# A four-bit feed-forward layer whose gate and up products run on unscaled codes, with the scales applied to partial sums

**Profiler page.** How to read it: one execution, slowest core, us unless ns; L and a number is a source line. 1 busy time by engine, 2 the same in 40 slices (tenths; PEclk the granted TensorE clock), 3 DMA queues, 4 the chain that set the end, 5 groups by cost and what they waited for, 6 DMA issues and landing times. The chain is left out here.

```text
span 3755.3 us, 70754 instructions
## 1 busy us (share of the span) xinstructions
PE 3175.1 (85%) x28608; PEld 1800.4 (48%) x28608; DVE 2142.1 (57%) x4148; ACT 1131.8 (30%) x2102; POOL 924.2 (25%) x716
## 2 busy tenths in 40 slices
PE   4899989999898629999977787788778679999998
PEld 2566767667677404444433343334333334444443
DVE  5555654755643377888875656666665564322332
ACT  3234233232330134333324233323422332222221
POOL 0121111211211107777750111111011042111111
PEclk9899889899997659999988898889889889999999
DMA  2000110110000060000000000000000050000000
GB/s 84 13 13 2 36 35 2 35 35 2 24 19 8 23 235 1 0 0 0 0 20 1 1 2 1 1 1 1 1 1 1 4 121 27 11 11 11 11 11 23
DMA packets 40853, 78.02 MB, mean 21 GB/s; under 512 B 4104, under 2 KB 8968, under 8 KB 40584
## 3 DMA queue, kind: packets, MB, share of 16 engines
q1 hardware_dynamic: 40584, 74.06, 6.1%
HBM read 57.27 MB, written 16.78 MB: 20 GB/s over the span
## 5 line engine op out<-in xcount | busy, mean ns | idle before, releaser
L2596 DVE SCALAR_TENSOR_TENSOR fp_h<-fp_up,fp_silu 128x512 f32<-128x512 f32 x88 | 60.9, 692 | 396.1 <-issue 196.3
L2210 DVE TENSOR_REDUCE ra_mx<-ra_s 128x1 f32<-128x128 f32 (+3 forms) x512 | 227.1, 485 | 99.4 <-PE ra_s L1959 93.9
L2100 ACT ACTIVATE ra_prob<-ra_t 128x512 f32<-128x512 f32 (+3 forms) x512 | 196.7, 439 | 149.6 <-PE ra_t L1984 145.6
L2552 POOL TENSOR_TENSOR fp_h_lo<-fp_h,fp_h_hi 128x512 f16<-128x512 f32 x88 | 109.3, 1242 | 516.7 <-ACT fp_h_hi L2528 516.7
L1186 DVE SCALAR_TENSOR_TENSOR da_acc<-da_b,da_taps,da_acc 128x511 f32<-128x511 f32 (+2 forms) x216 | 160.4, 745 | 115.6 <-ACT da_acc L905 110.0
L1608 PE MATMUL tf_y<-tf_w,tf_h_hi 128*128 128x512 bf16 x512 | 195.1, 381 | 32.0 <-DVE tf_h_lo L1731 31.9
L1956 PE MATMUL ra_s<-ra_kT,ra_qT 64*128 64x128 f16 (+3 forms) x512 | 92.8, 359 | 137.8 <-DVE ra_mx L2210 127.1
L1686 POOL TENSOR_TENSOR tf_sq<-tf_h 128x512 f32<-128x512 f32 x120 | 178.1, 1484 | 84.4 <-DVE tf_h L1726 83.3
L1629 PE MATMUL tf_z<-tf_xT_hi,tf_w 128*128 128x512 f16 x512 | 195.9, 383 | 1.4 <-DVE tf_xT_lo L231 1.4
L1630 PE MATMUL tf_z<-tf_xT_lo,tf_w 128*128 128x512 f16 x512 | 195.6, 382 | 0.0
L1609 PE MATMUL tf_y<-tf_w,tf_h_lo 128*128 128x512 bf16 x512 | 194.6, 380 | 0.0
(11 more groups left out here) (377 smaller groups left out, 8242.2 us busy)
## 6 DMA issues: line engine op xcount, KB each, us to landing
fp_words<-fp_words SPq DMA_DIRECT2D x33, 256.0 KB
da_x_in<-x SPq DMA_DIRECT2D x8, 1024.0 KB, 5.6
da_x_res<-x SPq DMA_DIRECT2D x8, 1024.0 KB, 5.5
mixed<-da_x_res SPq DMA_DIRECT2D x8, 1024.0 KB, 4.3
io_x<-mixed SPq DMA_DIRECT2D x8, 1024.0 KB, 13.3
out<-io_x SPq DMA_DIRECT2D x8, 1024.0 KB, 4.3
fp_scl<-fp_scales SPq DMA_DIRECT2D x33, 128.0 KB
tq_stage<-W_fc_T SPq DMA_DIRECT2D x16, 256.0 KB, 5.5
```

The source lines that it names most:

```text
L2100: act.activation(wedge(j, e, k), t_ps[step(j, k, e) % RING][:, k * P:T], ACT.Exp, scale=SCORE_SCALE).then_inc(ev["exp_done"].sem, 1)
L2210: dve.reduce_max(mx[:, j % 2, t, e:e + 1], s_ps[e][:, 0:(t + 1) * P], AX).then_inc(ev["mx_ready"].sem, 1)
```

**Old kernel.**

| quantity | value |
|---|---|
| median of 3 runs | 3739.74 us |
| the profiled execution | 3757.32 us, span 3755.3 us |
| granted TensorE clock, mean | 0.903 of full speed |
| TensorE busy | 3175.1 us (85%) |
| VectorE busy | 2142.1 us (57%) |
| ScalarE busy | 1131.8 us (30%) |
| GpSimd busy | 924.2 us (25%) |

**Computes.**

```
w_gu   = dequant_fp4(gate_up_packed, gate_up_scales, 128)   # [2*1408, 512], one scale per output and 128 inputs
w_down = dequant_fp4(down_packed, down_scales, 128)         # [512, 1408]
gate_up = einsum('bsh,oh->bso', x, w_gu)
gate, up = gate_up[..., :1408], gate_up[..., 1408:]
h = silu(gate) * up
y = einsum('bsi,hi->bsh', h, w_down)
return y / sqrt(mean(y * y, axis=-1) + 1e-6)
```

**Modification.** Gate and up weights are kept as the bare code values in one fp16 tensor, w_gu, with no scale and no low part; only the down weights are still scaled and split. For each input group k and each of gate and up, TensorE makes a partial sum of two matmuls (codes x input hi, codes x input lo) into one of four PSUM banks, used in turn. The scale is then one number per partition. ScalarE copies the partial sums of groups 0 and 1 out of PSUM with it (four copies), GpSimd adds the second to the first for gate and for up, and VectorE folds groups 2 and 3 in with a multiply-add (four folds). Silu and h read the sums from SBUF. The norm's transposes use the same four banks and all stand between the last two y products; before, they had two banks. Scales are loaded per tile for the down weights only, and once as a small table for gate and up.

```diff
+RINGS = 4
...
+        w_gu = s.sb("w_gu", [P, JC, 2, W], F16)
+        w_hi, w_lo = s.sb("w_hi", [P, JC, W], F16), s.sb("w_lo", [P, JC, W], F16)
+        NPART = 2 * KC
+        scl16, gu_scl = s.sb("scl16", [P, JC * NPART], F16), s.sb("gu_scl", [P, JC * NPART], F32)
...
+        def decode_act(act, m):
+            if m < 2:
+                return
+            k, d = m - 2, (m - 2) // KINDS
+            if is_down(k):
+                act.wait_ge(val_ready, d + 1)
+                act.activation(w_hi[:, d, :], val[:, d % 2, :], ACT.Copy).then_inc(hi_cut, 1)
+            else:
+                act.wait_ge(bits_ready, k + 1)
+                act.activation(w_gu[:, d, k % KINDS, :], as_f16(k), ACT.Copy, scale=2.0 ** 14).then_inc(code_cut, 1)
...
-        g_ps, u_ps = s.ps("gate"), s.ps("up")
-        ln = LayerNormFront(s, x_sb, ident, half, order=by_nibble, spare=g_ps)
+        g_acc, u_acc = s.sb("g_acc", [P, 2, T], F32), s.sb("u_acc", [P, 2, T], F32)
+        second = s.sb("second", [P, 2, T], F32)
+        part_ps = [s.ps(f"part{k}") for k in range(RINGS)]
+        ln = LayerNormFront(s, x_sb, ident, half, order=by_nibble, banks=part_ps)
...
-            def product(out, j, kind):
-                for k in range(KC):
-                    hi, lo = (w[:, j, kind, k * P:(k + 1) * P] for w in (w_hi, w_lo))
-                    pe.matmul(out[:, :], hi, ln.hi[:, k, :], start=(k == 0), stop=False)
-                    pe.matmul(out[:, :], hi, ln.lo[:, k, :], start=False, stop=False)
-                    mm = pe.matmul(out[:, :], lo, ln.hi[:, k, :], start=False, stop=(k == KC - 1))
-                return mm
+            def free(i, n):
+                if n % NPART < 4:
+                    pe.wait_ge(ev["started"].sem, ev["started"].upto(i, 4 * (n // NPART) + n % NPART + 1))
+                else:
+                    pe.wait_ge(ev["folded"].sem, ev["folded"].upto(i, 4 * (n // NPART) + n % NPART - 3))
+
+            def partial(i, j, kind, k):
+                n = j * NPART + 2 * k + kind
+                if n >= RINGS:
+                    free(i, n - RINGS)
+                out, codes = part_ps[n % RINGS], w_gu[:, j, kind, k * P:(k + 1) * P]
+                pe.matmul(out[:, :], codes, ln.hi[:, k, :], start=True, stop=False)
+                pe.matmul(out[:, :], codes, ln.lo[:, k, :], start=False, stop=True).then_inc(ev["part_ready"].sem, 1)
...
+                    for k in range(KC):
+                        for kind in range(2):
+                            partial(i, j, kind, k)
                     if 1 <= j < JC - 1:
                         down(i, j - 1)
...
                 down(i, JC - 2)
                 if not last:
-                    ln.transposes(pe, i + 1, range(2, KC))
+                    pe.wait_ge(ev["folded"].sem, ev["folded"].upto(i))
+                    ln.transposes(pe, i + 1)
                 down(i, JC - 1)
...
+            def start(i, j):
+                for part in range(4):
+                    n, kind = j * NPART + part, part % 2
+                    act.wait_ge(ev["part_ready"].sem, ev["part_ready"].upto(i, n + 1))
...
+                        dst = (g_acc, u_acc)[kind][:, j % 2, :]
...
+                        dst = second[:, kind, :]
+                    act.activation(dst, part_ps[n % RINGS][:, :], ACT.Copy, scale=gu_scl[:, n:n + 1]).then_inc(ev["started"].sem, 1)
+
             def trip(i, first, last):
                 for j in range(JC):
                     if first:
                         decode_between(act, decode_act, j)
-                    act.wait_ge(ev["gate_ready"].sem, ev["gate_ready"].upto(i, j + 1))
+                    start(i, j)
+                    act.wait_ge(ev["folded"].sem, ev["folded"].upto(i, 4 * (j + 1) - 1))
...
-                    act.activation(silu[:, j % 2, :], g_ps[:, :], ACT.Silu, scale=1.0 / (XS * FS)).then_inc(ev["silu_ready"].sem, 1)
+                    act.activation(silu[:, j % 2, :], g_acc[:, j % 2, :], ACT.Silu, scale=1.0 / XS).then_inc(ev["silu_ready"].sem, 1)
                     act.wait_ge(ev["h_ready"].sem, ev["h_ready"].upto(i, j + 1))
...
+                    for kind, acc in enumerate((g_acc, u_acc)):
+                        pool.wait_ge(ev["started"].sem, ev["started"].upto(i, 4 * j + kind + 3))
+                        pool.tensor_tensor(acc[:, j % 2, :], acc[:, j % 2, :], second[:, kind, :], ALU.add).then_inc(ev["paired"].sem, 1)
...
+            def fold(i, j, k, kind):
+                n, acc = j * NPART + 2 * k + kind, (g_acc, u_acc)[kind]
+                dve.wait_ge(ev["part_ready"].sem, ev["part_ready"].upto(i, n + 1))
+                if k == 2:
+                    dve.wait_ge(ev["paired"].sem, ev["paired"].upto(i, 2 * j + kind + 1))
+                else:
+                    dve.wait_ge(ev["folded"].sem, ev["folded"].upto(i, 4 * j + kind + 1))
+                dve.scalar_tensor_tensor(out=acc[:, j % 2, :], in0=part_ps[n % RINGS][:, :], scalar=gu_scl[:, n:n + 1], in1=acc[:, j % 2, :],
+                                         op0=ALU.mult, op1=ALU.add).then_inc(ev["folded"].sem, 1)
...
+                    if between:
+                        between.pop(0)()
+                    for k in range(2, KC):
+                        for kind in range(2):
+                            fold(i, j, k, kind)
+                        if k < KC - 1 and between:
+                            between.pop(0)()
+                    while between:
+                        between.pop(0)()
                     dve.wait_ge(ev["silu_ready"].sem, ev["silu_ready"].upto(i, j + 1))
-                    dve.wait_ge(ev["up_ready"].sem, ev["up_ready"].upto(i, j + 1))
+                    dve.wait_ge(ev["folded"].sem, ev["folded"].upto(i, 4 * (j + 1)))
```

More of the change, by code:

```diff
@@ L2358, in fp4_ffn @@
         x_stored = s.sem("x_stored")
-        w_hi, w_lo = s.sb("w_hi", [P, JC, KINDS, W], F16), s.sb("w_lo", [P, JC, KINDS, W], F16)
-        words, scl = s.sb("words", [P, LOADS, W], I32), s.sb("scl", [P, LOADS, W], F16)
+        w_gu = s.sb("w_gu", [P, JC, 2, W], F16)
+        w_hi, w_lo = s.sb("w_hi", [P, JC, W], F16), s.sb("w_lo", [P, JC, W], F16)
+        NPART = 2 * KC
+        scl16, gu_scl = s.sb("scl16", [P, JC * NPART], F16), s.sb("gu_scl", [P, JC * NPART], F32)
+        words, scl = s.sb("words", [P, LOADS, W], I32), s.sb("scl", [P, 2, W], F16)
         moved, bits = s.sb("moved", [P, 2, W], I32), s.sb("bits", [P, 2, W], I32)
@@ L2366, in fp4_ffn, with is_down, codes_upto, downs_upto @@
         loaded = [s.sem(f"loaded{k}") for k in range(LOADS)]
+        scl_loaded = [s.sem(f"scl_loaded{k}") for k in range(2)]
         moved_ready, bits_ready, val_ready = s.sem("moved_ready"), s.sem("bits_ready"), s.sem("val_ready")
[L2368 to L2372, removed]
+        code_cut, hi_cut, lo_cut = s.sem("code_cut"), s.sem("w_hi_cut"), s.sem("w_lo_cut")
+        nib_ready, shift_ready, gu_in, gu_ready = s.sem("nib_ready"), s.sem("shift_ready"), s.sem("gu_in"), s.sem("gu_ready")
+        def is_down(m):
+            return m % KINDS == KINDS - 1
+        def codes_upto(m):
+            return 2 * (m // KINDS) + m % KINDS + 1
+        def downs_upto(m):
+            return m // KINDS + 1
         def decoded_until(j):
@@ L2388, in load_weights @@
                     sp.wait_ge(moved_ready, m - LOADS + 1)
-                    sp.wait_ge(val_ready, m - LOADS + 1)
                 cols = slice(m * W, (m + 1) * W)
                 sp.dma_start(words[:, b, :], a["fp4_words"][:, cols].unsqueeze(0).broadcast_to([NIB, WPG, W])).then_inc(loaded[b], 16)
-                sp.dma_start(scl[:, b, :], a["fp4_scales"][cols].partition_broadcast(P)).then_inc(loaded[b], 16)
-        def decode_pool(pool, m):
[L2397 to L2405, removed]
+                if m == 0:
+                    sp.dma_start(scl16[:, :], a["fp4_gu_scales"]).then_inc(gu_in, 16)
+                if is_down(m):
+                    d = m // KINDS
+                    if d >= 2:
+                        sp.wait_ge(val_ready, d - 1)
+                    sp.dma_start(scl[:, d % 2, :], a["fp4_scales"][cols].partition_broadcast(P)).then_inc(scl_loaded[d % 2], 16)
+        def decode_pool(pool, m):
+            if m >= 2 and is_down(m - 2):
+                d = (m - 2) // KINDS
+                pool.wait_ge(hi_cut, d + 1)
+                pool.tensor_tensor(w_lo[:, d, :], val[:, d % 2, :], w_hi[:, d, :], ALU.subtract).then_inc(lo_cut, 1)
         def as_f16(m):
             return bits[:, m % 2, :].bitcast(F16).rearrange("p (w e) -> p w e", e=2)[:, :, 1]
+        def decode_act(act, m):
[8 more added lines that the diff above has]
+                act.activation(w_gu[:, d, k % KINDS, :], as_f16(k), ACT.Copy, scale=2.0 ** 14).then_inc(code_cut, 1)
         def decode_dve(dve, m):
             if m < TILES:
-                dve.wait_ge(loaded[m % LOADS], 32 * (m // LOADS + 1))
+                dve.wait_ge(loaded[m % LOADS], 16 * (m // LOADS + 1))
                 if m >= 2:
@@ L2417, in decode_dve @@
```

(90 more changed lines are left out.)

**Outcome.** The edit cost 3.0% of the run time.

The changed kernel took 3865.69 us (median of 4 runs, 3861.5 to 3876.4) against 3742.5 us before (median of 4 runs): ratio 1.0302, 95% interval 1.0272 to 1.0333, so 123 us slower. The two profiled executions differ by less, 3859.4 - 3755.3 = 104 us of span. The layers in front of the change run the same instructions but their time varies from run to run, so what follows compares the four-bit layer trip by trip.

A forecast was written before the change was run, and what follows sets the result against it. After the change a closed loop through ScalarE, GpSimd and VectorE was to bound: laps 88, norm steps 10 and trip end 7 make 105 us a trip; seven trips add 126 us, the first 25, giving 3890 us (3825 to 3970).

The forecast's parts named there:

- The lap: Four-bit stage, from ScalarE's h_hi back to its next copies: one closed lap per chunk takes 8.0 us, eleven laps 88 us.
- the hops: Waits between engines in one lap of the closed loop, counted on top of the instruction times: 0.3 us.
- The norm steps between folds and h: VectorE's norm steps standing partly between folds and h: about twelve a trip, by rows of 0.68 and 1.07 us, 10 us.
- The end of a trip: Transposes wait for the last fold and four y copies come before the next start: 7 us a trip.
- The sum of a trip: A four-bit trip takes 105 us, 18 more than before; seven trips give 126 us.
- The first trip: Decoding on ScalarE and VectorE joins the lap, fewer scale loads give some back: net 25 us longer.
- The total: Whole changed kernel: 3890 us, range 3825 to 3970; chance of slower 0.93.
- TensorE's time for a chunk: Before the change, 36 matmuls a chunk at 0.211 us each take about 7.7 us.
- The 149 us for the eight matmuls dropped: Dropping 8 of 36 matmuls a chunk on TensorE would alone be worth 88 x 8 x 0.211 = 149 us.
- The other side: Engines overlap across chunks and TensorE stays the limit: saves about 130 us, ending near 3610 us; chance of faster 0.05.

**Why the prediction was right in sign, and where its sizes were off.**

The main cause of the measured outcome: the change puts ScalarE's copies, GpSimd's adds, VectorE's folds, silu, h and h_hi into one closed loop that is walked once per chunk, and a lap of it (7.96 us where no norm step stands in it, 8.3 to 9.2 us where norm steps or GpSimd's root do) is longer than the 7.77 us that TensorE needed for a chunk before. The eight matmuls saved per chunk are therefore worth nothing. Of the 13.3 us that a trip grew, 11 x (7.96 - 7.77) = 2.1 us are the bare lap, 6.8 us the norm steps and GpSimd's roots that stand in it, and the remaining 4.4 us the end of the trip, where the transposes, the y copies and the next start follow each other. Shown by: with a third matmul in every partial sum, so 36 a chunk as before, a trip took 100.2 us against 100.3 us and the kernel 3870.02 us; with GpSimd's two adds left out and all else kept, a trip took 77.1 us and the kernel 3685.33 us, below the 3749.84 us of the kernel before on the same chip; with all norm steps moved ahead of the folds, a trip took 94.5 us.

The prediction named this loop, the norm steps that stand in it, the longer end of a trip and a longer first trip, and the direction and the mechanism came out so. The sizes of the additions were too large: 151 us summed, against 108 us in the traces and 123 us between the medians.

- **The lap.** Forecast as 8.0 us, measured 7.96 us. Term by term, forecast and measured: copies 1.80 and 1.90, adds 2.54 and 2.52, folds 2.07 and 2.27 (silu, which the sum left out, holds h back by 0.20), h 0.69 and 0.73, h_hi 0.63 and 0.54; the hops, 0.3 us on top in the forecast, are in the measured terms, since instructions on one engine follow each other 0.05 to 0.1 us closer than their lengths say. That 8.0 and 7.96 lie so close is in part luck: the silu that was left out and the hops counted on top nearly cancel.
- **The norm steps between folds and h.** Forecast as 10 us a trip, as twelve steps of 0.68 and 1.07 us; the first ten laps of a trip exceed 7.96 us by 6.8 us together, of which 0.8 us are the two roots that GpSimd takes ahead of its adds. This was the largest miss per trip. The steps follow each other every 0.6 us, and the 1.07 us for the norm's scaling was a mean that a few long ones (up to 1.57 us) had drawn up: its median is 0.74 us in the kernel before and 0.73 us in the changed one. That the steps are in the lap at all is shown by the run with all of them ahead of the folds: 94.5 us a trip.
- **The end of a trip.** Forecast as 7 us; the last lap of a trip is 14.15 us, 6.2 us over a normal one. In the kernel before, the laps around the end of a trip (12.10 and 5.18 us) were together 1.7 us over two normal ones.
- **The sum of a trip.** Forecast 105 us, measured 100.3; over seven trips 93 us more than before, not 126.
- **The first trip.** Forecast 25 us longer; measured 15 us. The 25 us were an estimate without rows behind it, and are the second term that was too large.
- **The total.** Forecast 3890 us in a range of 3825 to 3970; measured 3865.69. The traces give 93 + 15 = 108 us, while the medians differ by 123 us; the profiled execution of before (3757.32 us) was 15 us slower than the median of the timed ones, and in which layer those 15 us lie can't be read from one pair of traces.
- **TensorE's time for a chunk.** The prediction gives 36 matmuls as about 7.7 us from 0.211 us each, which is 7.6; the 0.211 us is 200 us over all 948 matmuls of a window, the short transposes among them. Between matmuls of 128x512 the spacing is 0.216 us, and the chunk took 7.77 us. The 149 us for the eight matmuls dropped are by this 152.
- **The other side.** The forecast gave 0.05 to TensorE staying the limit and a time near 3610 us. It did not come about. In the run without the adds, whose chain is 2.5 us shorter, the shortest laps are 6.13 us and TensorE is busy for 191.5 of 200 us: there it is near its limit of 6.0 us a chunk, though a trip still takes 77.1 us.

What failed among the expectations of the experiments: doing ScalarE's copies ahead of silu of the chunk before, GpSimd's h_lo behind the next adds and TensorE's y product a chunk later, without changing any instruction, was expected to leave TensorE as the limit near 3690 us and gave 3807.03 us, since a second loop through the four PSUM banks and VectorE then bound, at 7.0 to 8.1 us for most chunks and about 10 us for one in each trip; this loop is read from the trace and not shown by a run of its own. Doing so on ScalarE and GpSimd alone was expected at 3845 us and gave 4034.2 us: the loop then runs through TensorE, and a lap of it, summed as 8.1 us, took 9.80 us at full clock and 12.59 us where most of TensorE's y matmuls ran at half rate.

**What to carry to other kernels.**

Before moving work off the busiest engine onto others, follow the program order of each engine and add up the longest closed chain per iteration: if it is longer than the busy engine's own time, the work saved is not seen, although every engine shows idle time. When each engine begins the next iteration is then worth more than the amount of its work, but opening one loop shows the next: reordering three engines gave back 9.4 us of a trip, and reordering only two of them added 25 us. Put side work of an engine where it waits anyway, not between two links of the chain.

**What the runs showed of the hardware that was not expected.**

- VectorE's h with both tensor inputs in SBUF takes 0.69 us alone and 1.74 us when a GpSimd add of 128x512 fp32 runs beside it. A fold, with one tensor input in PSUM, takes 0.75 us whether it runs inside such an add (at 3416.90 us in the changed kernel) or after it (at 3418.12 us). In these two traces the one that starts first keeps its time: where h started just ahead of such an add (3343.09 and 3343.11 us, in the run with only ScalarE's and GpSimd's order changed) h took 0.69 us and the add 1.80 us instead of 1.27.
- Instructions on one engine start before the end of the one before them in the trace: ScalarE's copies every 0.57 us with lengths of 0.67 us, VectorE's folds every 0.66 us with 0.74 us. A chain summed from lengths and hops is then too long by a few per cent.
- With 28 matmuls a chunk in a trip of 100 us the granted clock from 3300 to 3500 us was 0.95; with 36 in the same time it was 1.00, so work added to TensorE went with a higher clock, and neither moved the trip. In the loop that ran through TensorE two neighbouring laps with the same instructions had 1.00 and 0.73, with the y matmuls of 128x512 at 0.215 and 0.43 us apart, and took 9.80 and 12.59 us. The Trainium skill's page "TensorE: Matmul & The Clock Gate", Part 1, names two rates, 1.2 and 2.4 GHz; the two spacings of 0.43 and 0.215 us in this trace agree.
